# Expert down products with the second weights stationary, in fp32r parts, in a two-layer mixture-of-experts tower

## What was changed

The down product has w2 stationary and the hidden values moving, both split in two fp32r parts, in three passes per chunk, so that its result lies with features on the partitions. Gelu is written in place in PSUM; ScalarE copies the high part to SBUF (VectorE for the last part of the first layer) and VectorE subtracts it from PSUM for the low part; only then is the bank free. Up and down products have four banks each. The gates lie along the columns, so they are turned, stored to DRAM and read back broadcast to all partitions, one row per expert; VectorE multiplies by them and GpSimd adds to the sum. GpSimd also splits w2. The first layer's biases are written to the sum at the start, and its results are no longer turned; the second layer's are turned at the end and added to `h`.

```diff
-UP_BANK = ((0, 1), (0, 1, 6, 7))
+UP_BANK = (0, 1, 6, 7)
+DOWN_RING = 4
+LAST_ORDER = ((0, 2, 1), (0, 1))
 # sync: gates through DRAM
+            sp.wait_ge(wsel_t_ready, 3)
+            sp.dma_start(gates_dram[0][:], wsel_t).then_inc(gates_stored[0], 16)
+            load_gate(0, 0)
+            load_gate(0, 1)
...
 # gpsimd
+            def split_and_add(layer, e):
+                K, n = NPARTS[layer], layer * E + e
+                if n + 2 < 2 * E:
+                    pool.wait_ge(hidden_done[layer], (e + 1) * GROUPS[layer])
+                    split_w1(n + 2, e % 2)
+                add_out(layer, e * K)
+                if n + 1 < 2 * E and n:
+                    split_w2(n + 1)
+                for k in range(1, K):
+                    add_out(layer, e * K + k)
...
+            for n in range(2):
+                split_w2(n)
+            for e in range(E):
+                split_and_add(0, e)
 # scalar
-                    act.activation(to, bank[UP_BANK[layer][g % len(UP_BANK[layer])]][:, 0:n], ACT.Gelu, **bias).then_inc(hidden_ready[layer], 1)
+                    act.wait_ge(hidden_done[layer], piece(layer, e, k, c) + 1)
+                    act.activation(values, values, ACT.Gelu, **bias).then_inc(hidden_ready[layer], 1)
+                    if layer == 0 and k == 2:
+                        continue
+                    act.wait_ge(hidden_ready[layer], piece(layer, e, k, c) + 1)
+                    act.copy(hid_hi[layer][:, c, first:first + n], values).then_inc(hid_hi_ready[layer], 1)
 # vector
+            def hidden_low(layer, e, k):
...
+                    if layer == 0 and k == 2:
+                        dve.wait_ge(hidden_ready[0], piece(0, e, 2, c) + 1)
+                        dve.tensor_copy(high, values).then_inc(hid_hi_last, 1)
+                        dve.wait_ge(hid_hi_last, e * FC + c + 1)
+                    else:
+                        dve.wait_ge(hid_hi_ready[layer], (e * 2 + k) * FC + c + 1)
+                    dve.tensor_tensor(hid_lo[layer][:, c, first:first + n], values, high, ALU.subtract).then_inc(hid_lo_ready[layer], 1)
+            def scale_out(layer, n):
...
+                dve.wait_ge(gate_loaded[layer][e % 2], e // 2 * 16 + 16)
+                dve.wait_ge(down_done[layer], n + 1)
+                if n >= 2:
+                    dve.wait_ge(acc_added[layer], n - 1)
+                dve.tensor_tensor((out_f, out_g)[layer][n % 2][:, 0:width], down_bank(layer, e, k)[:, 0:width], (gate_f, gate_g)[layer][e % 2][:, first:first + width], ALU.mult).then_inc(out_scaled[layer], 1)
+            def low_steps(layer, begin):
+                K = NPARTS[layer]
+                for n in range(begin * K, E * K):
+                    scale_out(layer, n)
+                    hidden_low(layer, n // K + 1, n % K)
...
+            for k in (1, 2):
+                hidden_low(0, 0, k)
 # (the routing follows here)
...
+            hidden_low(0, 1, 0)
             dve.wait_ge(idx_ready, FT)
...
 # tensor
+            def up_part(layer, e, k):
...
+                for c in range(FC):
...
+                    elif e or k:
+                        pe.wait_ge(hid_lo_ready[layer], piece(layer, e, k, c) - FC + 1)
...
+            def down(layer, e, k):
...
+                pe.wait_ge(w2_split, (e + layer * E) * 2 + 2)
+                slot = slot_of(layer, e, k)
+                if slot >= DOWN_RING:
+                    pe.wait_ge(out_scaled[layer], slot - DOWN_RING + 1)
                 for c in range(FC):
-                    mm = pe.matmul(bank[2 + k % RING[layer]][0:rows, 0:D], hid[:, c, P * t:P * t + rows], w2[i][:, c, :], start=(c == 0), stop=(c == FC - 1))
-                mm.then_inc(expert_done[layer], 1)
+                    pe.wait_ge(hid_lo_ready[layer], n * FC + c + 1)
+                    w = slice(D * c, D * (c + 1))
+                    mm = product3(to[:, 0:width], (w2_hi[e % 2][:, w], w2_lo[e % 2][:, w]), (hid_hi[layer][:, c, cols], hid_lo[layer][:, c, cols]), start=(c == 0), stop=(c == FC - 1))
+                mm.then_inc(down_done[layer], 1)
+            def expert_steps(layer, begin):
+                for e in range(begin, E):
+                    for k in (LAST_ORDER[layer] if e == E - 1 else range(NPARTS[layer])):
+                        down(layer, e, k)
+                        up_part(layer, e + 1, k)
...
+            down(0, 0, 0)
+            up_part(0, 1, 0)
+            down(0, 0, 1)
+            up_part(0, 1, 1)
+            turn_weights()
+            pe.wait_ge(wsel_t_ready, 1)
+            down(0, 0, 2)
+            expert_biases(0)
+            up_part(0, 1, 2)
...
+            expert_steps(0, 1)
...
-            turn_results(1)
-            pe.wait_ge(moe_t_ready, 3)
+            pe.wait_ge(acc_added[0], E * NPARTS[0])
             project_out(1)
```

More of the change, by code:

```diff
@@ L206, in tower, with r_part @@
         h_lo = arena_r[:, FT * P:2 * FT * P]
[L207 to L210, removed]
+        def r_part(first, n):
+            return arena_r[:, first:first + FC * n].rearrange("p (c n) -> p c n", n=n)
+        hid_hi = (r_part(2304, NF), r_part(2304, L))
+        hid_lo = (r_part(6408, NF), r_part(6408, L))
+        w2_hi = [qk_lo[0][:, FF * i:FF * (i + 1)] for i in range(2)]
+        w2_lo = [arena_r[:, 10512 + FF * i:10512 + FF * (i + 1)] for i in range(2)]
+        gate_f = [part(FT * P * i, FT * P) for i in range(2)]
+        out_f = [part(2304 + HALF * i, HALF) for i in range(2)]
+        wsel_t = part(3328, FT * P, rows=slice(0, E))
+        gate_i = part(4480, 2, P, rows=slice(0, E * TB)).bitcast(I32)
+        gate_w = part(4736, 2, P, rows=slice(0, E * TB))
+        gate_no = part(4992, 2, P, rows=slice(0, E * TB))
+        wsel_g = part(5248, P, rows=slice(0, E * TB))
+        acc_f = part(17048, FT * P)
         of = part(0, B, RES, D)
@@ L217, in tower @@
         z_one = part(16384, NT, 130)
-        hid_g = [part(4096 * i, FC, L) for i in range(2)]
-        acc_g = part(8192, TB, D)
+        gate_g = [part(8192 + L * i, L) for i in range(2)]
+        out_g = [part(10240 + HALF * i, HALF) for i in range(2)]
+        acc_g = part(11264, L)
+        final = part(12288, TB, D)
         fwd_single = sb("fwd_single", [P, 258])
@@ L357, in tower @@
         hidden_ready = [sem("hidden_ready0"), sem("hidden_ready1")]
-        expert_done = [sem("expert_done0"), sem("expert_done1")]
-        acc_ready = [sem("acc_ready0"), sem("acc_ready1")]
+        hid_hi_ready = [sem("hid_hi_ready0"), sem("hid_hi_ready1")]
+        hid_hi_last = sem("hid_hi_last")
+        hid_lo_ready = [sem("hid_lo_ready0"), sem("hid_lo_ready1")]
+        down_done = [sem("down_done0"), sem("down_done1")]
+        out_scaled = [sem("out_scaled0"), sem("out_scaled1")]
+        acc_added = [sem("acc_added0"), sem("acc_added1")]
+        acc_biased = sem("acc_biased")
+        w2_split = sem("w2_split")
+        gates_stored = [sem("gates_stored0"), sem("gates_stored1")]
+        gate_loaded = [[sem(f"gate_loaded{layer}{i}") for i in range(2)] for layer in range(2)]
+        gate_inputs = sem("gate_inputs")
+        final_turned = sem("final_turned")
+        final_ready = sem("final_ready")
         z_ready = sem("z_ready")
@@ L367, in tower, with slots, slot_of, down_bank @@
         gates = sem("gates")
+        gates_dram = [nc.dram_tensor("gates_f", [E, FT * P], F32), nc.dram_tensor("gates_g", [E * TB, P], F32)]
+        def slots(layer):
+            return [(e, k) for e in range(E) for k in (LAST_ORDER[layer] if e == E - 1 else range(NPARTS[layer]))]
+        def slot_of(layer, e, k):
+            return slots(layer).index((e, k))
+        def down_bank(layer, e, k):
+            return bank[2 + slot_of(layer, e, k) % DOWN_RING]
+        def up_bank(layer, e, k, c):
+            return bank[FIRST_UP_BANK[c] if (layer, e, k) == (0, 0, 0) else UP_BANK[c]]
+        def piece(layer, e, k, c):
+            return (e * NPARTS[layer] + k) * FC + c
         def v_bank(t):
@@ L454, in load_b1 @@
                 sp.dma_start(b1[i][:], a["b1_f"][bass.ds(e, 1)].rearrange("o p c -> (o p) c")).then_inc(b1_loaded[i], 16)
[L456 to L467, removed]
@@ new lines, in load_weights @@
+            def load_weights(n):
+                layer, e, i = n // E, n % E, n % 2
+                if n >= 2:
+                    sp.wait_ge(w1_split, n * 2 - 2)
+                load_w1(layer, e, i)
+                if layer == 0:
+                    if e >= 2:
+                        sp.wait_ge(hidden_ready[0], (e - 1) * GROUPS[0])
+                    load_b1(e, i)
+                if n >= 2:
+                    sp.wait_ge(w2_split, n * 2 - 2)
+                load_w2(layer, e, i)
+            for n in range(2):
+                load_weights(n)
@@ new lines, in _ @@
+            for e in range(2, E):
+                load_weights(e + 1)
+                load_gate(0, e)
+            load_weights(E + 1)
+            sp.wait_ge(pv2_done, NT)
+            load_gate(1, 0)
+            load_gate(1, 1)
```

(141 more changed lines are left out.)

155 lines of the change are left out of this document (82 added, 73 removed).

## The program it belongs to

```python
# first expert block: every expert on every row, then the two chosen are weighed
hid = gelu(einsum('bfd,edh->befh', h, w1) + b1[None, :, None, :])      # exact gelu
all_out = einsum('befh,ehd->befd', hid, w2) + b2[None, :, None, :]
moe_out = sum(take(all_out, topk_idx) * topk_w[..., None])
of = moe_out @ pout_w + pout_b                                          # then irfft and layernorm
...
# second expert block
for e in range(8):
    h = gelu(xg @ w1[e])
    y = where(bin_ids == e, h @ w2[e], y)
out = zeros.at[token_ids].add(w * y)
```

## The kernel as it stood

| | us |
|---|---|
| median of 3 runs | 665.07 (664.85 to 665.87) |
| time of the profiled execution | 665.37 |
| its span in the trace | 663.5 |
| TensorE matmul busy | 595.5 (90%) |
| VectorE / ScalarE / GpSimd busy | 327.2 / 266.3 / 150.2 |
| share of the chain that ended last: TensorE | 80% |
| of it, down products (L1333) | 19% |
| down products, busy, 1,088 matmuls | 144.9 |

### Profiler output for the unedited kernel

One profiled execution on the slowest core, in us unless ns is written; L12 is line 12 of the kernel. 1 busy time (PEld: TensorE's weight loads), 2 busy tenths in 40 slices (PEclk: granted clock), 3 DMA queues, 4 the chain that ended last, 5 costly groups with the idle time before them and its releaser, 6 DMA issues.

```text
span 663.5 us, 14285 instructions
## 1 busy us (share of the span) xinstructions
PE 595.5 (90%) x5525; PEld 506.1 (76%) x5525; DVE 327.2 (49%) x1026; ACT 266.3 (40%) x490; POOL 150.2 (23%) x230
## 2 busy tenths in 40 slices
PE   3377899999999999889786999999949999999997
PEld 2355687888887877779575888888846898999997
DVE  2446677777777777613856222122389342222222
ACT  2144645544545454434432444443106444333331
POOL 9970122121212111130125111121022100111110
PEclk9869799999999999999997999999977999999999
DMA  5225455544455546000000111201100001010101
GB/s 172 68 67 132 96 122 131 135 107 96 101 125 134 130 96 158 5 18 1 1 0 1 33 32 35 60 33 33 33 0 1 1 1 33 33 33 32 63 16 33
DMA packets 26986, 39.82 MB, mean 60 GB/s; under 512 B 5081, under 2 KB 18145, under 8 KB 26882
## 3 DMA queue, kind: packets, MB, share of 16 engines
q1 hardware_dynamic: 26932, 39.07, 23.8%
HBM read 12.84 MB, written 1.05 MB: 21 GB/s over the span
## 4 chain that ended last, share of the span: by engine, by line
PE 80%; DVE 10%; POOL 6%; ACT 2%; issue 1%; DVEq 0%; POOLq 0%; ACTq 0%
PE bank L1333 19%; PE bank L1206 11%; PE bank L1110 8%; PE bank L1112 7%; PE bank L1111 7%; PE bank L1165 7%; PE bank L1191 6%; PE bank L1192 5%; PE bank L1472 4%; POOL arena_r L503 4%; DVE ln L795 1%; PE bank L1282 1%; POOL rstd L529 1%; DVE stats L784 1%; PE bank L1175 1%
## 5 line engine op out<-in xcount | busy, mean ns | idle before, releaser
L1333 PEld LDWEIGHTS bank<-w,arena 128*128 128x128 f32 (+1 forms) x1088 | 135.9, 187 | 19.4 <-DVE arena L987 6.3
L1333 PE MATMUL bank<-w,arena 128*128 128x128 f32 (+1 forms) x1088 | 144.9, 278 | 6.4 <-DVE arena L987 5.7
L720 ACT ACTIVATE arena<-bank,b 128x512 f32<-128x512 f32 (+2 forms) x96 | 51.2, 545 | 73.3 <-PE bank L1112 73.3
L835 DVE CUSTOM_DVE_ANT_0 arena<-bank,arena 128x128 f32<-128x128 f32 (+3 forms) x128 | 62.8, 490 | 34.2 <-PE bank L1165 21.0
L1165 PE MATMUL bank<-arena_r 128*128 128x512 f32 (+1 forms) x192 | 77.6, 405 | 2.3 <-DVE max_part L837 1.3
L677 ACT ACTIVATE arena<-bank 128x512 f32<-128x512 f32 (+3 forms) x120 | 55.0, 469 | 46.3 <-PE bank L1192 44.6
L1191 PE MATMUL bank<-arena_r 128*128 128x512 f32 x192 | 70.6, 368 | 1.6 <-ACT arena L677 0.7
L987 DVE SCALAR_TENSOR_TENSOR arena<-bank,wsel_f,arena 128x128 f32<-128x128 f32 (+1 forms) x72 | 25.1, 349 | 89.0 <-PE bank L1333 88.6
L1192 PE MATMUL bank<-arena_r 128*128 128x512 f32 x192 | 67.6, 352 | 0.0
L720 ACT ACTIVATE arena<-bank 128x512 f32<-128x512 f32 x64 | 38.2, 597 | 62.2 <-PE bank L1112 61.3
L987 DVE SCALAR_TENSOR_TENSOR arena<-bank,wsel_g,arena 128x128 f32<-128x128 f32 x64 | 22.4, 351 | 79.1 <-PE bank L1333 79.1
(11 more groups left out here) (199 smaller groups left out, 1085.3 us busy)
## 6 DMA issues: line engine op xcount, KB each, us to landing
arena_r<-arena SPq DMA_DIRECT2D x80, 256.0 KB, 4.5
arena_r<-qk_lo SPq DMA_DIRECT2D x16, 256.0 KB, 5.4
w<-in_w_f SPq DMA_DIRECT2D x16, 256.0 KB, 3.0
w<-in_w_g SPq DMA_DIRECT2D x16, 256.0 KB, 2.9
inverse<-in_inverse SPq DMA_DIRECT2D x1, 896.0 KB
fwd_pair<-in_fwd_pair SPq DMA_DIRECT2D x1, 768.0 KB
w_head<-in_w_qk SPq DMA_DIRECT2D x8, 64.0 KB, 4.8
hidden<-h SPq DMA_DIRECT2D x1, 512.0 KB, 3.2
```

The costliest lines, as they stand in the source:

```text
L720: act.activation(to, bank[UP_BANK[layer][g % len(UP_BANK[layer])]][:, 0:n], ACT.Gelu, **bias).then_inc(hidden_ready[layer], 1)
L835: dve.tensor_tensor_reduce(masked_rows[:, 0:width], sm[m % 2][:, 0:width], mask_w[:, HALF - width:], 1.0, -3.0e38, ALU.add, ALU.max, to).t ...
L1333: mm = pe.matmul(bank[2 + k % RING[layer]][0:rows, 0:D], hid[:, c, P * t:P * t + rows], w2[i][:, c, :], start=(c == 0), stop=(c == FC - 1))
```

## On the chip

Faster: a run takes 0.79% less time than it did.

The changed kernel takes 659.7 us (median of 4 runs, 659.26 to 661.14), the kernel before in the same comparison 664.99 us: a ratio of 0.9921, with an interval of 0.9904 to 0.9939. That is 5.3 us less. The profiled execution spans 657.8 us, against 663.5 us before.

The account below looks back on a forecast made before the run. The prediction took TensorE to set the pace in both expert stretches. Net savings of 5 to 6 us in the second layer and 4 us in the first, together about 10 us, gave 665 to 655 us, range 645 to 668.

Parts of the forecast that it names:

- Second layer, 11.3 us an expert: Second layer's steady stretch: 48 passes of 512 columns at 0.235 us replace 12.8 us per expert, saving about 11 us.
- 5 to 6 us given back at its start and end: Second layer: first parts pass gelu, copy and subtraction; end adds scaling, addition, transposes, last addition; net gain 5 to 6 us.
- First layer, 13 us an expert because the four banks stall: First layer's experts, 14.65 us before: ScalarE nearly as long as TensorE, stalls on four banks, about 10 us saved.
- the turning of results that fell away: After the first layer's experts: results need no turning afterwards, 2 us more saved.
- The start gives back some 8 us: First layer's opening: VectorE splits before routing, w2 split after two GpSimd additions, gates via DRAM; layer's net gain 4 us.
- The strongest way to the other side, late gates that hold the ring, and 14.5 us per expert: Late gates hold down banks, in-place gelu slows experts: first layer loses 8 us, second saves 3, 670 us; slower given 0.15.

## Afterwards

### Why the prediction was right in direction and half in size

The forecast was 655 us, 10 us less; the kernel measured 659.7 us against 665.0 us, 5.3 us less and inside the range. Two terms were mis-sized, in opposite directions: the first layer's opening by 9 us against the change, the second layer by 4 us in its favour. That the total still lies inside the range is in part luck.

**The main cause of the gain: a cheaper product in the second layer.** Before, four float32 matmuls of 128 columns made a down tile, and an up group with a tile took 1.60 us; after, three fp32r passes with 512 columns moving do a tile's work in 0.70 us, at 0.232 us per pass, and up group and down work take 1.39 us. An expert fell from 12.8 to 11.15 us, and the second layer by 9.9 us. When the kernel before streamed twice the columns through its down tile, the time rose by 108 us, and a pair by 0.82 us. So the float32 columns are the larger part of the price: 0.82 us for 512 of them, against 0.70 us for three fp32r passes of 512. These 0.12 us are somewhat over half of the 0.21 us that a pair fell by; the rest is a cost of the old tile that does not grow with its columns, and what it is stays open. When the kernel before ran up groups and down tiles in blocks of four, nothing changed (ratio 0.9999), so no part of the gain is shown to come from ending their alternation. Leaving out one of the three passes of the changed kernel brought an undisturbed expert to 9.3 us: TensorE sets the pace there after the change, as the prediction had it.

**The main cause of the loss: the first down product of the first layer waited for a split.** It started 38.4 us after the layer's first up product instead of 19.7 us. GpSimd got its input for the routing only after VectorE had split the hidden values of expert 0, then made two additions of 4.5 us each, and split the first second weights behind them; TensorE stood still from 348.4 to 365.2 us. Counted from the first up product, the queue adds up to the start of the down product: 24.8 us until VectorE hands over the input of the routing (15.3 us before the change), 2.1 us to the end of the step that GpSimd makes of it, 9.0 us for the additions, 2.5 us for the split. With that split moved ahead of the additions and nothing else changed, the kernel took 645.7 us, 14 us less than the changed kernel.

Point by point:

- "Second layer, 11.3 us an expert": right, 11.15 us.
- "5 to 6 us given back at its start and end": too much, 2.6 us (2.3 us at the end, 0.3 us at the start). The first down product came 0.3 us later after the first up product than before, and the end, with scaling, addition, transposes and last addition, cost 6.5 us against 4.2 us. The experts themselves saved 12.5 us, where 11 were forecast. So the second layer's net was 9.9 us, not 5 to 6.
- "First layer, 13 us an expert because the four banks stall": right in size and way: 12.70 us in the last five of the six experts, 9.2 us saved over the stretch of six, where 10 were forecast. TensorE's waits for VectorE's subtraction come twice per expert, 0.28 and 0.56 us, in the up groups right after the 512-column part. With one pass fewer an expert still took 11.67 us, so the expert gained only 1.03 of the 1.9 us that TensorE saved. The last expert and what follows it to the end of the first transform back took 2.5 us less; how much of it is the turning of results that fell away (2 us forecast) is not separated.
- "The start gives back some 8 us": this is the step that failed. The way was named, split behind two additions, but it was priced at 8 us; the stretch from the first up product to the first down product of expert 1 grew by 17.2 us. The prediction did not add up the queue: the wait for VectorE's splits, the routing step on GpSimd, both additions and the split, all ahead of a product on which the rest hangs. The first layer ended 5.6 us slower, where a gain of 4 us was forecast.
- "The strongest way to the other side, late gates that hold the ring, and 14.5 us per expert": not borne out. In the changed kernel TensorE's waits between its first down product and that of expert 2, 4.8 us in all, are for bias copies, subtractions and the routing weights, and none for a gate; VectorE's first scaling by a gate followed its work before without a gap. The experts ran at 12.70 us.

Once the wait was over, TensorE's clock made up a small part of the 17.2 us. In the wait, with TensorE idle, the granted clock was 0.59, and after it eight passes of 512 columns took 0.43 us each, the lower of its two levels (1.2 GHz), until 368.3 us; from then on they took 0.23 us. That is about 1.6 us. With the split moved ahead eight passes took as long after a wait of only 2.67 us, so these 1.6 us are not owed to the long wait. The lower level also came back in expert 1, whose stretch took 15.25 us at a granted clock of 0.82, against 12.70 us for each expert after it.

### What to carry to other kernels

When a product gets a new preparation step, such as a split of its weights, look where that step stands in its engine's queue: here one move of two calls, ahead of additions that TensorE was not waiting for, was worth more than twice the whole change (14.0 against 5.3 us). A steady rate is well forecast from the rows, and it was here in both layers; the opening needs the queue of each engine written out and added up. Before pricing a slow matmul by its operand layout, stretch one dimension and see which one it follows.

### What the runs showed of the hardware that was not expected

Small VectorE instructions whose inputs and outputs lie in SBUF waited out a large GpSimd addition beside them. In the kernel with the routing moved ahead, an addition of a constant to 9 elements per partition took 4.46 us and a product of two SBUF tiles of that size 4.28 us, each beside a GpSimd addition of 4.5 us. In the changed kernel the same two ran while GpSimd was idle:

```profile
376.14 0.16 DVE L1094 TENSOR_SCALAR odds<-odds 128x9 f32<-128x9 f32 x1
...
376.59 0.17 DVE L1098 TENSOR_TENSOR share<-odds,share 128x9 f32<-128x9 f32 x1
```

They took 0.16 and 0.17 us there. The kernel before had this wait as well, so over 8 us of its routing were GpSimd's additions:

```profile
345.65 4.52 DVE L961 TENSOR_SCALAR odds<-odds 128x9 f32<-128x9 f32 x1 [0.54 <-POOL odds L594]
...
350.45 4.34 DVE L965 TENSOR_TENSOR share<-odds,share 128x9 f32<-128x9 f32 x1
```

VectorE's subtractions with one input in PSUM did not wait: in the kernel with the early split they took 0.69 us beside the same additions, as elsewhere:

```profile
358.38 4.57 POOL L709 TENSOR_TENSOR base<-base,ln_b 128x2048 f32<-128x2048 f32 x1
358.79 0.69 DVE L1042 TENSOR_TENSOR arena_r<-bank,arena_r 128x512 fp32r<-128x512 f32 x1 [0.49 <-ACT arena_r L824]
```

The Trainium skill says in "SBUF — State Buffer", section "Who interferes with whom", that a VectorE instruction with two SBUF inputs contends with a GpSimd instruction that reads SBUF, while one with at most one SBUF input, outside the modes that use two ports, does not. This case's trace agrees: 4.28 us against 0.17 us for the product with two SBUF inputs, and 0.69 us with GpSimd busy or idle for the subtraction from PSUM. The section also says that an instruction in a mode that uses two ports contends with GpSimd, and that there the one that issues second blocks for the whole instruction of the other. The addition of a constant has one SBUF input and took 4.46 us; whether it ran in such a mode, no run here shows.

Float32 columns cost 0.205 us per 128, fp32r columns 0.232 us per 512 and pass: by the columns, three passes are 15% cheaper than one float32 product of the same size (0.70 against 0.82 us).
